# Constant matmuls on TensorE ahead of three stages of a vision tower with a routed feed-forward

## The chip, the cores and the metric

One core of one Trainium2 chip. The metric is device time in microseconds, the median of several runs.

## The reference, cut to what matters

```python
patches = _patchify(x)                                  # 64 images, 36 patches of 768
h = concat([cls, patches @ W.T + b], 1) + pos_embedding # 64 x 37 x 256
h = h + attention(layernorm(h))                         # 16 heads, feature map exp(...)
# routed feed-forward, on g = layernorm(h)
xn = g * rsqrt(mean(g * g) + EPS) * rms_w
scores = softmax(xn @ gate_w.T)                         # 8 experts
top1_idx, top1_score = argmax(scores), max(scores)
for e in range(E):
    y = silu(xn @ W1[e] + b1[e]) @ W2[e] + b2[e]
    out = where(top1_idx == e, y, out)
result = h + out * top1_score
```

## The kernel before

The 2368 tokens are 19 tiles of 128. Stage 1 embeds one tile at a time on TensorE: 18 matmuls of split (high and low) parts, and one that adds the table of position, class token and bias. Attention runs over 8 groups of images, and then a residual stage computes each token's routing logits. The routing itself is a chain of small VectorE steps; TensorE adds two products to it (ranks and totals) and then 19 products of one-hot tiles, which build the tables of token index and score for 26 expert slots. The expert stage gathers the rows of a slot by indirect DMA, and VectorE normalizes them into `x_sb`; TensorE transposes them and multiplies by the expert's W1 and W2. VectorE and ScalarE begin the expert stage only when the routing tables are complete and all expert weights have been loaded.

Of the kernel before, what the change touches and what calls it, by code (L numbers as in the profile page):

```python
# [19 lines left out]
F32 = mybir.dt.float32  # L20
F32R = mybir.dt.float32r
# [5 lines left out]
P = 128  # L27
# [34 lines left out]
def inside(i, n):  # L62
    return not isinstance(i, int) or 0 <= i < n

def after(eng, sem, count):

    if not isinstance(count, int) or count > 0:
        eng.wait_ge(sem, count)
# [10 lines left out]
def vit_kernel(nc, xin, w_all, Rm, tok_b, cls_tok, pos, small_d, bo, W1, b1, W2, b2, consts, ids, out):  # L80
    with ExitStack() as ctx:
# [3 lines left out]
        def sem(name):  # L85
            return ctx.enter_context(nc.semaphore(name))
# [29 lines left out]

        low = Region(0, 2 * EB)
        wemb_hi = low.put("wemb_hi", [P, KP, D], F32R)
        wemb_lo = low.put("wemb_lo", [P, KP, D], F32R)  # L120
        x_raw = [low.put(f"x_raw{p}", [P, KP + 1, P], F32) for p in range(2)]
# [38 lines left out]
        upper_r = top.put("upper_r", [P, P], F32R)  # L160
# [94 lines left out]
        def bk(i):  # L255
            return bank[i // 2][:, i % 2, :]
# [4 lines left out]

        s = {}
        for name in (
            "w_in0 w_in1 w_rest_in tab_in cst_in zeroed w_emb_hi w_emb_lo w_hi w_split tab_sum tab_hi tab_done blk_done rbd_zero r_in "
            "x_in0 x_in1 x_in2 x_in3 x_hi_ready x_lo_ready emb_half emb_mm h_ready bn_done var_ready std_ready rstd_ready xhat_ready "
            "xhat_T xn_hi_ready xn_lo_ready tail_zero bo_hi bo_ready "
            "v_mm q_mm k_mm v_ready q_hi_ready q_lo_ready sq_ready k_hi_ready k_lo_ready sk_ready fq_mm fk_mm "
            "qp_ready kp_ready pair_T pair_ready kv_mm kv_ready z_ready s_mm o_mm s_copied out_ready "
            "oh_ready ol_ready wo_mm h2_bn h2_mv h2_std h2_rstd h2_kept mr_saved g_ready h2_saved gate_done gT_mm gT_ready logits_mm "
            "rt rt_act rt_pe st_hot_ready hot_ready hot_mm payload_ready payload_pool gather_table tables "  # L270
            "wff_in bias_in "
            "gi_ready si_ready row_in0 row_in1 x_ready row_copied x_T xT_ready w1_a w1_b w2_hi_ready w2_lo_ready s1_mm pre_act act_ready act_hi_ready act_lo_ready s2_mm b2_added o_ready "
            "o_saved"
        ).split():
            s[name] = sem(name)
        S = type("S", (), s)
# [305 lines left out]
        def _(dve):  # L582
            V = nc.vector

            V.memset(tab[:].bitcast(F32), 0.0).then_inc(S.tab_done, 1)
            for h in range(2):
                dve.wait_ge(S.w_emb_hi, h + 1)
# [295 lines left out]
        def _(pe):  # L883
            def mm(o, lhsT, rhs, first, last):
                return nc.tensor.matmul(o, lhsT, rhs, start=first, stop=last, skip_group_check=True)  # L885

            def mm3(o, w, x, first, last):

                mm(o, w[1], x[0], first, False)
                mm(o, w[0], x[1], False, False)  # L890
                return mm(o, w[0], x[0], False, last)

            def project(g, which, pair):
                for m in range(KD):
                    for k in range(KD):
                        ins = mm3(bank[pair][:, m, 0:GC],
                                  (wq_hi[:, which, k, m * P:(m + 1) * P], wq_lo[:, which, k, m * P:(m + 1) * P]),
                                  (xn_hi[:, k, bass.ds(g * GC, GC)], xn_lo[:, k, bass.ds(g * GC, GC)]),
                                  k == 0, k == KD - 1)  # L900
                return ins

            def stage1(i, p):
                if inside(i, NT):
                    after(pe, S.h_ready, i - 1)
                    after(pe, S.bn_done, i - 1)
                    for k in range(KP):
                        if k % HB == 0:
                            pe.wait_ge(S.x_lo_ready, 2 * i + k // HB + 1)
                            if isinstance(i, int) and i == 0:  # L910
                                pe.wait_ge(S.w_emb_lo, k // HB + 1)
                        ins = mm3(bk(p)[:, 0:D], (x_hi[p][:, k, :], x_lo[p][:, k, :]),
                                  (wemb_hi[:, k, :], wemb_lo[:, k, :]), k == 0, False)
                        if k == HB - 1:
                            ins.then_inc(S.emb_half, 1)
                    if isinstance(i, int) and i == 0:
                        pe.wait_ge(S.tab_done, 2)
                    mm(bk(p)[:, 0:D], x_hi[p][:, KP, :], tab[:], False, True).then_inc(S.emb_mm, 1)
                if isinstance(i, int) and i == NT:
                    pe.wait_ge(S.w_split, 1)  # L920
                    pe.wait_ge(S.xn_lo_ready, -(-GC // P))
                    project(0, 2, 2).then_inc(S.v_mm, 1)
                if isinstance(i, int) and i == NT + 1:
                    pe.wait_ge(S.w_split, 2)
                    pe.wait_ge(S.bn_done, NT)
                    project(0, 0, 0).then_inc(S.q_mm, 1)
                j = i - 2
                if isinstance(j, int) and j == 0:
                    pe.wait_ge(S.cst_in, CST)
                if inside(j, NT):  # L930
                    pe.wait_ge(S.xhat_ready, j + 1)
                    after(pe, S.xn_lo_ready, j - 1)
                    for k in range(KD):
                        ins = nc.tensor.transpose(bk(2 + p)[:, k * P:(k + 1) * P], xhat[p][:, k * P:(k + 1) * P], ident)  # L934
                    ins.then_inc(S.xhat_T, 1)
            pipeline(pe, NT, 2, stage1)

# [131 lines left out]
            pe.wait_ge(S.rt, 7)  # L1070
            mm(bk(5)[:, 0:R], upper_r[:], onehot[:].rearrange("p e i -> p (e i)"), True, True)
            mm(bk(6)[:, 0:R], ones_r[:], onehot[:].rearrange("p e i -> p (e i)"), True, True).then_inc(S.rt_pe, 1)
            pe.wait_ge(S.payload_ready, 1)
            pe.wait_ge(S.payload_pool, 2)
            for i in range(NT):
# [6 lines left out]
            def x_T(t, p):  # L1082
                pe.wait_ge(S.x_ready, t + 1)
                after(pe, S.xT_ready, t)
                for k in range(KD):
                    ins = nc.tensor.transpose(bk(6)[:, k * P:(k + 1) * P], x_sb[:, k * P:(k + 1) * P], ident)  # L1086
                ins.then_inc(S.x_T, 1)

            def body4(i, p):
                q = 1 - p  # L1090
                if isinstance(i, int) and i == 2:
                    x_T(1, 1)
                t = i - 2
                if inside(t, NS):
                    pe.wait_ge(S.xT_ready, t + 1)
                    pe.wait_ge(S.w1_a, t + 1)
                    pe.wait_ge(S.w1_b, t + 1)
                    after(pe, S.pre_act, t - 1)
                    for f in range(KF):
                        for k in range(KD):  # L1100
                            ins = mm(bank[p][:, f // 4, f % 4 * P:(f % 4 + 1) * P], w1_s[p][:, k, f * P:(f + 1) * P],
                                     xT[p][:, k, :], k == 0, k == KD - 1)
                    ins.then_inc(S.s1_mm, 1)
                if inside(i - 1, NS) and not (isinstance(i, int) and i == 2):
                    x_T(i - 1, q)
                t = i - 3
                if inside(t, NS):
                    e = pe.value_load(e_tile[0:1, bass.ds(t, 1)], min_val=0, max_val=NE - 1)
                    after(pe, S.o_ready, t)
                    pe.wait_ge(S.act_ready, t + 1)  # L1110
                    for k in range(KF - KS):
                        c = KD * FF + k * D
                        mm(bk(7)[:, 0:D], act_f[q][:, k, :], wff[:, bass.ds(e, 1), c:c + D].rearrange("p a n -> p (a n)"),
                           k == 0, False)
                    pe.wait_ge(S.w2_lo_ready, t + 1)
                    pe.wait_ge(S.act_lo_ready, t + 1)
                    for k in range(KS):
                        ins = mm3(bk(7)[:, 0:D], (act_hi[q][:, k, :], act_lo[q][:, k, :]),
                                  (w2_hi[q][:, k, :], w2_lo[q][:, k, :]), False, k == KS - 1)
                    ins.then_inc(S.s2_mm, 1)  # L1120
            pe.wait_ge(S.tables, 1)
            pipeline(pe, NS, 3, body4)

# [52 lines left out]
```

## Time and profile before

| what | before |
|---|---|
| median of 3 runs | 477.31 us (477.01 to 478.1) |
| span of the profiled execution | 472.7 us |
| PE busy | 425.3 us (90%) |
| DVE busy | 308.7 us (65%) |
| ACT busy | 244.4 us (52%) |
| POOL busy | 177.7 us (38%) |
| mean granted TensorE clock | 0.958 |

The span runs from the first to the last instruction of one execution; no separate time of that execution is recorded, and the timed runs are other executions. PE is TensorE, DVE VectorE, ACT ScalarE and POOL GpSimd. The granted clock is given as a share of full speed.

### The profile page before, as it was taken

What the parts mean: (1) busy time and instruction counts of PE and PEld (TensorE: products, weight loads), DVE (VectorE), ACT (ScalarE), POOL (GpSimd) and SP (SyncE); (2) the same over time, 40 slices, a digit from 0 to 9 for tenths busy, and PEclk for the clock granted to TensorE, in tenths of its full rate; (3) what the DMA queues carried; (4) which work ended last, traced back from release to release, by engine and by line L of the source; (5) the groups of instructions that cost most, each with busy time, mean ns of one, the idle gap of its engine ahead of it and who ended that gap; (6) DMA issues with size and microseconds to landing.
All of it is one profiled execution on the core that took longest, in us unless ns stands there. A gap on an engine that the chain in (4) does not pass through costs nothing.

```text
span 472.7 us, 10180 instructions
## 1 busy us (share of the span) xinstructions
PE 425.3 (90%) x3255; PEld 401.0 (85%) x3256; DVE 308.7 (65%) x560; ACT 244.4 (52%) x443; POOL 177.7 (38%) x256
## 2 busy tenths in 40 slices
PE   3899979999999999988996248999999999999992
PEld 3899978889899899877896247999999999999981
DVE  3677894474474564555665827778778887877860
ACT  3655655353353353324554046667667666766740
POOL 3777810000000000101331244666676666667642
PEclk9999999999999999997998559999999999999997
DMA  8655219300000000007916930111111111111100
GB/s 295 219 161 189 79 48 383 104 1 0 2 0 0 0 0 0 0 1 276 346 46 106 343 109 13 32 36 45 39 34 33 35 33 33 40 37 34 22 2 0
DMA packets 22296, 37.56 MB, mean 79 GB/s; under 512 B 4957, under 2 KB 15731, under 8 KB 22020
## 3 DMA queue, kind: packets, MB, share of 16 engines
q1 hardware_dynamic: 19780, 31.44, 20.7%
q0 software_dynamic: 2496, 5.87, 4.4%
q8 instruction: 11, 0.18, 0.2%
q14 instruction: 9, 0.07, 0.0%
HBM read 32.36 MB, written 5.92 MB: 81 GB/s over the span
## 4 chain that ended last, share of the span: by engine, by line
PE 79%; DVE 10%; DMA 3%; issue 3%; POOL 2%; ACT 1%; SPq 1%; DVEq 1%; POOLq 0%
PE bank L885 73%; PE bank L968 3%; DMA tab_add<-tok_b 1%; DVE g_tok L719 1%; PE bank L1086 1%; PE bank L934 1%; PE bank L1000 1%; DMA out<-o_sb,si 1%; POOL payload L387 1%; DVE bn L708 1%; DVE wq_lo L632 1%; DMA row<-rows_scratch,gi 1%; DVE x_sb L874 1%; DVE xhat L620 1%; POOL act_lo L424 0%
## 5 line engine op out<-in xcount | busy, mean ns | idle before, releaser
L885 PE MATMUL bank<-xT,w_s 128*128 128x128 f32 x832 | 98.4, 277 | 0.0
L885 PEld LDWEIGHTS bank<-xT,w_s 128*128 128x128 f32 x832 | 96.6, 194 | 0.0
L380 POOL TENSOR_TENSOR ol<-outT,oh 128x256 fp32r<-128x256 f32 x19 | 14.3, 757 | 167.8 <-ACT oh L493 167.8
L424 POOL TENSOR_TENSOR act_lo<-act_f,act_hi 128x640 fp32r<-128x640 f32 x26 | 40.3, 1549 | 49.6 <-ACT act_hi L565 35.2
L849 DVE TENSOR_TENSOR act_f<-bank,b_c 128x1024 f32<-128x1024 f32 x26 | 31.8, 1224 | 26.2 <-PE bank L885 26.0
L369 POOL TENSOR_TENSOR x_lo<-x_raw,x_hi 128x384 fp32r<-128x384 f32 x38 | 39.2, 1053 | 18.5 <-ACT x_hi L446 16.5
L885 PE MATMUL bank<-wemb_hi,x_lo 128*128 128x256 f32 x114 | 35.3, 310 | 7.1 <-POOL x_lo L369 7.0
L885 PE MATMUL bank<-w_hi,act_lo 128*128 128x256 f32 x130 | 41.5, 320 | 0.0
L885 PE MATMUL bank<-wff,act_f 128*128 x156 | 38.2, 381 | 1.3 <-DVE o_sb L864 0.7
L853 DVE TENSOR_TENSOR w_lo<-wff,w_hi 128x1280 fp32r<-128x1280 f32 x26 | 38.5, 1481 | 0.0
L562 ACT ACTIVATE act_f<-act_f 128x1024 f32<-128x1024 f32 x26 | 27.6, 1062 | 20.7 <-DVE act_f L849 20.7
L557 ACT COPY w_s<-wff 128x1024 f32 x26 | 27.1, 1041 | 18.9 <-DMA wff<-W 18.9
L885 PE MATMUL bank<-w_hi,act_hi 128*128 128x256 f32 x130 | 36.7, 282 | 0.0
L885 PE MATMUL bank<-w_lo,act_hi 128*128 128x256 f32 x130 | 36.7, 282 | 0.0
L885 PEld LDWEIGHTS bank<-qp,kv_sb 128*128 128x128 f32 x256 | 35.3, 191 | 1.7
L551 ACT CAST w_hi<-wff 128x1280 fp32r x26 | 32.7, 1259 | 6.8 <-PE bank L885 5.6
L414 POOL DMA_INDIRECT out<-o_sb,si x26 | 29.4, 1129 | 13.4 <-issue 7.2
L885 PE MATMUL bank<-wemb_lo,x_hi 128*128 128x256 f32 x114 | 33.5, 294 | 0.0
L885 PE MATMUL bank<-wemb_hi,x_hi 128*128 128x256 f32 x114 | 33.5, 294 | 0.0
L572 ACT ACTIVATE xT<-bank,small 128x128 f32<-128x128 f32 x52 | 16.3, 364 | 33.1 <-PE bank L1086 33.1
L885 PE MATMUL bank<-qp,kv_sb 128*128 128x37 f32 x256 | 33.4, 260 | 0.0
L885 PE MATMUL bank<-xn_hi,wq_lo 128*128 (+1 forms) x96 | 31.1, 324 | 1.1 <-DVE blk L640 1.1
(195 smaller groups left out, 1105.7 us busy)
## 6 DMA issues: line engine op xcount, KB each, us to landing
wff<-W SPq DMA_DIRECT2D x16, 1024.0 KB, 12.5
x_raw<-xin SPq DMA_DIRECT2D x19, 448.0 KB, 3.8
rows_scratch<-h_tok SPq DMA_DIRECT2D x4, 512.0 KB, 5.0
w_raw<-w_all SPq DMA_DIRECT2D x1, 1024.0 KB, 9.2
b_bc<-b SPq DMA_DIRECT2D x1, 1024.0 KB, 9.3
w_raw<-w_all SPq DMA_DIRECT2D x2, 384.0 KB, 4.1
row<-rows_scratch,gi POOLq DMA_INDIRECT x26, 2.8
out<-o_sb,si POOLq DMA_INDIRECT x26, 2.4
```

Of the source, the lines that this page charges most:

```text
L369: nc.gpsimd.tensor_tensor(x_lo[p % 2][:, ks, :], x_raw[p][:, ks, :], x_hi[p % 2][:, ks, :].bitcast(F32), ALU.subtract).then_inc(S.x_lo_rea ...
L380: nc.gpsimd.tensor_tensor(ol[p][:], outT[:, :, bass.ds(i * P, P)], oh[p][:].bitcast(F32), ALU.subtract).then_inc(S.ol_ready, 1)
L414: nc.gpsimd.indirect_dma_start(out_rows, bass.IndirectOffsetOnAxis(ap=si[p][:, 0:1], axis=0), o_sb[:], None, bounds_check=T - 1, oob_is_er ...
L424: nc.gpsimd.tensor_tensor(act_lo[p][:], act_f[p][:, KF - KS:, :], act_hi[p][:].bitcast(F32), ALU.subtract).then_inc(S.act_lo_ready, 1)
L551: nc.scalar.copy(w2_hi[p][:].rearrange("p k d -> p (k d)"), wff[:, bass.ds(e, 1), W2S:].rearrange("p a n -> p (a n)")).then_inc(S.w2_hi_re ...
L557: nc.scalar.copy(w1_s[q][:, 0, :], wff[:, bass.ds(e, 1), 0:FF].rearrange("p a n -> p (a n)")).then_inc(S.w1_a, 1)
L562: nc.scalar.activation(act_f[p][:], act_f[p][:], ACT.Silu).then_inc(S.act_ready, 1)
L572: ins = nc.scalar.mul(xT[q][:, k, :], bk(6)[:, k * P:(k + 1) * P], rms_c[:, k:k + 1])
L849: V.tensor_tensor(act_f[p][:], bank[p][:].rearrange("p a (b t) -> p (a b) t", t=P), b1_c[:, bass.ds(e, 1), :].rearrange("p a k -> p (a k)" ...
L853: V.tensor_tensor(w2_lo[p][:].rearrange("p k d -> p (k d)"), wff[:, bass.ds(e, 1), W2S:].rearrange("p a n -> p (a n)"), w2_hi[p][:].rearra ...
L885: return nc.tensor.matmul(o, lhsT, rhs, start=first, stop=last, skip_group_check=True)
L968: ins = nc.tensor.transpose(o[:, (2 * c + m) * P:(2 * c + m + 1) * P], buf[:, m, 2 * j:2 * j + 2, :].rearrange("p b t -> p (b t)"), ident)
```

## The change

28 matmuls on a zeroed tile are put ahead of the first patch tile, 52 on the constant `upper_r` behind the routing's two products, and 36 ahead of the expert stage. All write bank 4 and nothing reads what they write. VectorE zeroes the new tile first of all.

```diff
         low = Region(0, 2 * EB)
+        warm = low.put("warm", [P, 2 * P], F32R)
...
+            V.memset(warm[:].bitcast(F32), 0.0).then_inc(S.warm_zero, 1)
             V.memset(tab[:].bitcast(F32), 0.0).then_inc(S.tab_done, 1)
...
+            def keep_busy(x, n):
+                for _ in range(n):
+                    mm(bk(4)[:, 0:x.shape[1]], x[:, 0:P], x[:], True, True)
+
+            pe.wait_ge(S.warm_zero, 1)
+            keep_busy(warm, 28)
 
             def stage1(i, p):
...
             mm(bk(6)[:, 0:R], ones_r[:], onehot[:].rearrange("p e i -> p (e i)"), True, True).then_inc(S.rt_pe, 1)
+            keep_busy(upper_r, 52)
             pe.wait_ge(S.payload_ready, 1)
             pe.wait_ge(S.payload_pool, 2)
             for i in range(NT):
...
+            keep_busy(upper_r, 36)
             pe.wait_ge(S.tables, 1)
             pipeline(pe, NS, 3, body4)
```

## Rows read from the trace of the kernel before

**Rows 1.** Timeline, start of the kernel: start, duration (us), instruction, idle before and releaser.

```profile
13.58 0.58 PE L885 MATMUL bank<-tab,x_hi 128*128 128x256 f32 x1 [2.40 <-DVE tab L601]
...
16.52 0.29 PE L885 MATMUL bank<-wemb_hi,x_lo 128*128 128x256 f32 x1
```

**Rows 2.** Timeline, from the one-hot products into the expert stage.

```profile
268.43 4.25 PE L885 MATMUL bank<-payload,sp_hot 128*128 128x78 f32 x19 [9.01 <-POOL payload L387]
...
276.63 1.04 ACT L557 COPY w_s<-wff 128x1024 f32 x1 [18.90 <-DMA wff<-W]
...
276.99 0.41 DVE L874 TENSOR_SCALAR x_sb<-row 128x256 f32<-128x256 f32 x1 [3.69 <-DMA row<-rows_scratch,gi]
...
279.79 8.73 PE L885 MATMUL bank<-xT,w_s 128*128 128x128 f32 x64
...
294.27 3.74 PE L885 MATMUL bank<-xT,w_s 128*128 128x128 f32 x32
```

**Rows 3.** Stretch table: stretch, length, busy us and instructions by engine, clock, DMA share, GB/s.

```profile
255.00:260.00 5.00, 2.11 (x10) 1.72 (x9) 2.89 (x11) 1.99 (x3) 0.00 (x0) 0.55 1.03 98
```

More of the change, by code:

```diff
@@ L263, in vit_kernel @@
         for name in (
-            "w_in0 w_in1 w_rest_in tab_in cst_in zeroed w_emb_hi w_emb_lo w_hi w_split tab_sum tab_hi tab_done blk_done rbd_zero r_in "
+            "w_in0 w_in1 w_rest_in tab_in cst_in zeroed w_emb_hi w_emb_lo w_hi w_split warm_zero tab_sum tab_hi tab_done blk_done rbd_zero r_in "
             "x_in0 x_in1 x_in2 x_in3 x_hi_ready x_lo_ready emb_half emb_mm h_ready bn_done var_ready std_ready rstd_ready xhat_ready "
```

## The prediction

> The added matmuls write a bank that nobody reads, so they can help only by raising TensorE's clock before work that bounds the kernel. I take the three places in turn.
>
> First tile: TensorE then waits for the embedding table. Its next matmul starts at 13.58 us, released by VectorE's table write [rows 1], which comes after a DMA. Finishing the tile sooner only lengthens that idle gap, and after it I expect the clock low again. The low-clock stretch from 13.58 to 16.52 us [rows 1] would shrink by at most half, 1.5 us. I count 0.1.
>
> Routing: the 19 one-hot products take 4.25 us at the low clock [rows 2]; 32 expert products at the high clock take 3.74 us, 0.117 each [rows 2]. At that pace 19 need 2.2 us, about 2 us less. But ScalarE's first weight copy waits until 276.63 us for the expert weights' DMA, and VectorE, which waits for the same loads, begins its first row at 276.99 [rows 2]. The earlier index table therefore moves the first row by at most 0.36 us. I count 0.3.
>
> First expert tile: 64 products take 8.73 us where twice 3.74 would be 7.48, so 1.25 us hang on the clock [rows 2]. The 36 matmuls, started near 271 and lasting 4.2 us at 0.117 each, end near 275; the products start at 279.79 with only transposes between. The clock was already falling between 255 and 260 us, with TensorE busy 2.11 of 5 us [rows 3]. So it has probably fallen again, and I count 0.3 of the 1.25.
>
> Sum: 0.1 + 0.3 + 0.3 is 0.7 us, 476.6 us.
>
> The strongest way to a slower kernel is that the clock rises late, the 52 matmuls at the 0.22 us of the low clock (4.25 over 19) run past 268.43 us and the 36 past the first row, which by 2 us of overrun gives 479.3 us.
>
> I predict 476.6 us, range 475.0 to 477.9; faster by over 0.2% 0.38, within 0.2% 0.48, slower by over 0.2% 0.14.

## The result and the profile after

The changed kernel takes 483.7 us (median of 6 runs, 481.49 to 484.28) against 477.16 us (6 runs, 474.87 to 478.11) for the kernel before, run beside it: a ratio of 1.014, interval 1.0111 to 1.0169. It is slower by 1.4%, about 6.5 us.

From the page of the kernel after: its busy times and the shares of the chain of work that ended last.

```profile
span 479.9 us, 10413 instructions
...
PE 451.1 (94%) x3371; PEld 426.6 (89%) x3372; DVE 308.6 (64%) x561; ACT 244.4 (51%) x443; POOL 177.8 (37%) x256
...
PE 84%; DVE 8%; issue 2%; DMA 2%; ACT 1%; POOL 1%; SPq 1%; DVEq 0%; POOLq 0%
```

TensorE is busy for 26 us more than before (425.3 us) and holds more of the chain (84% of the span in place of 79%). The busy times of VectorE, ScalarE and GpSimd have not changed by more than 0.1 us. The Trainium skill says in "Trainium Kernel Development and Optimization", Performance Expectations, that matmul busy time is a bad metric of how near a kernel is to its roofline, because matmuls are pipelined. This trace agrees that it is a bad metric, since TensorE's share rose from 90% to 94% while the kernel got slower, but for another reason: the added matmuls are work whose results nobody reads.

The counterpart of [rows 1], TensorE's timeline at the start of the kernel after: start, duration, instruction, idle before and releaser.

```profile
1.20 6.34 PE L887 MATMUL bank<-warm 128*128 128x256 f32 x28 [1.20 <-DVE warm L586]
...
7.63 0.28 PE L887 MATMUL bank<-wemb_hi,x_hi 128*128 128x256 f32 x1
...
13.90 0.38 PE L887 MATMUL bank<-tab,x_hi 128*128 128x256 f32 x1 [3.67 <-DVE tab L603]
...
17.64 0.29 PE L887 MATMUL bank<-wemb_hi,x_hi 128*128 128x256 f32 x1
```

The 28 matmuls did speed up the first tile: its matmuls take 0.28 us each and start 0.12 us apart, against 0.41 us each and 0.21 us apart in the kernel before. But the matmul that reads the table still starts only at 13.90 us, and the idle time before it grew from 2.40 to 3.67 us. From 14.24 to 17.64 us the matmuls are again long and 0.21 us apart.

The counterpart of [rows 2], the timeline of the kernel after from the routing's first product into the expert stage.

```profile
261.25 0.49 PE L887 MATMUL bank<-onehot,upper_r 128*128 128x152 f32 x1 [2.27 <-DVE onehot L760]
...
261.75 11.28 PE L887 MATMUL bank<-upper_r 128*128 128x128 f32 x52
...
269.43 1.45 POOL L388 TENSOR_TENSOR payload<-st_hot,t 128x494 fp32r<-128x494 f32 x1
...
272.83 4.21 PE L887 MATMUL bank<-payload,sp_hot 128*128 128x78 f32 x19
...
276.84 7.92 PE L887 MATMUL bank<-upper_r 128*128 128x128 f32 x36
...
281.45 1.05 ACT L558 COPY w_s<-wff 128x1024 f32 x1 [21.17 <-DMA wff<-W]
281.45 0.41 DVE L876 TENSOR_SCALAR x_sb<-row 128x256 f32<-128x256 f32 x1 [3.78 <-DMA row<-rows_scratch,gi]
...
284.56 0.65 PE L1096 MATMUL bank<-cst,x_sb 128*128 128x128 f32 x2
...
286.47 9.34 PE L887 MATMUL bank<-xT,w_s 128*128 128x128 f32 x64
...
301.46 3.74 PE L887 MATMUL bank<-xT,w_s 128*128 128x128 f32 x32
```

The payload is complete at 270.88 us (269.43 + 1.45), yet the one-hot products that read it start at 272.83, right behind the 52 constant matmuls. The first row is in `x_sb` at 281.86, yet its transposition starts at 284.56, right behind the 36. Neither of the two has idle time in front of it: TensorE is not waiting, it is still working through the constants.

The counterpart of [rows 3], the stretches behind it: length, busy us of PE, PEld, DVE, ACT and POOL with their instructions, granted clock, DMA share, GB/s.

```profile
265.00:270.00 5.00, 5.00 (x25) 5.00 (x25) 4.86 (x12) 0.00 (x0) 2.60 (x2) 0.50 0.96 361
270.00:275.00 5.00, 5.00 (x26) 5.00 (x25) 3.06 (x4) 0.00 (x0) 0.88 (x1) 0.50 1.06 386
275.00:280.00 5.00, 5.00 (x25) 5.00 (x25) 0.59 (x5) 0.00 (x0) 1.93 (x5) 0.50 0.68 227
280.00:285.00 5.00, 5.00 (x25) 4.81 (x24) 1.31 (x3) 1.05 (x1) 2.06 (x4) 0.50 0.21 53
285.00:290.00 5.00, 4.19 (x20) 4.01 (x20) 1.11 (x2) 4.64 (x7) 0.30 (x1) 0.50 0.09 26
```

```profile
261.25 23.51 PE bank L887 x109
```

109 matmuls in a row from the routing's first product on, 88 of them constants, with no other engine between them.

### The profile page after: what moved, and what is told of

The parts are those of the page before. It is cut to its first block, busy times and chain, and to the rows that moved or that the text cites. A ratio compares the mean times of both kernels' runs of the same rounds, so it can differ in the third digit from the quotient of the medians.

```text
span 479.9 us, 10413 instructions
## 1 busy us (share of the span) xinstructions
PE 451.1 (94%) x3371; PEld 426.6 (89%) x3372; DVE 308.6 (64%) x561; ACT 244.4 (51%) x443; POOL 177.8 (37%) x256
## 4 chain that ended last, share of the span: by engine, by line
PE 84%; DVE 8%; issue 2%; DMA 2%; ACT 1%; POOL 1%; SPq 1%; DVEq 0%; POOLq 0%
PE bank L887 78%; PE bank L977 3%; DMA tab_add<-tok_b 1%; PE bank L1096 1%; DVE g_tok L721 1%; PE bank L1009 1%; PE bank L943 1%; DVE wq_lo L634 1%; DVE bn L710 1%; DVE xhat L622 0%; DMA out<-o_sb,si 0%; DVE x_sb L876 0%; DVE w_lo L855 0%; DVE h_tok L610 0%; DVE xn_lo L628 0%
```

## The experiments

Theory A: the constant matmuls of the routing run at the low clock all the time, and TensorE works through its instructions in the program's order, so the 52 and the 36 delay work that is ready. Theory B: the loss comes from elsewhere, above all from the 28 matmuls, since the changed kernel's trace was already 2.5 us late when the routing began (261.25 against 258.71 us). The four kernels were run on one chip beside the kernel before (475.98 us, 25 runs, 472.7 to 478.01). The expected times below were written down while 477.16 us was the time of the kernel before; three of the four medians lie below the ranges given there. Taken times 477.16 us, the four measured ratios give 477.5, 482.3, 477.3 and 476.0 us, all inside them.

**Only the 28 matmuls.**

```diff
-            keep_busy(upper_r, 52)
...
-            keep_busy(upper_r, 36)
```

> Only the 28 matmuls ahead of the first patch tile; the 52 and the 36 are taken out. Theory A (the time is lost where the 52 and the 36 stand in TensorE's queue in front of work that is ready): the 28 cost what the trace of the changed kernel shows behind the first tiles, at most about 0.5 us, so 477 to 478 us, and the routing takes its old time (one-hot products to first expert product 11.4 us). Theory B (the 28 matmuls put the clock's falls elsewhere, since the changed kernel was already 2.5 us late when the routing began, and the rest follows from that lateness): 479.5 us or more.

Measured: 476.85 us, ratio 1.0008 (0.9974 to 1.0043). TensorE's timeline:

```profile
261.23 0.49 PE L887 MATMUL bank<-onehot,upper_r 128*128 128x152 f32 x1 [2.27 <-DVE onehot L760]
...
270.95 4.24 PE L887 MATMUL bank<-payload,sp_hot 128*128 128x78 f32 x19 [9.02 <-POOL payload L388]
```

The routing takes its old time and the one-hot products wait for the payload again. Theory B falls: the 28 alone cost nothing that these runs can tell from zero, though this trace too reaches the routing at 261.23 us.

**The 52 and the 36 without the 28.**

```diff
-            pe.wait_ge(S.warm_zero, 1)
-            keep_busy(warm, 28)
```

(the zeroed tile and its semaphore are left out as well)

> The 52 and the 36 matmuls alone, without the 28 and their zeroed tile. Theory A: the 52 end about 1.9 us after the payload is ready and the 36 about 2.6 us after the first row, so 4.5 us or somewhat more, 481.5 to 483 us; the granted clock stays 0.50 from the routing into the expert stage. Theory B: about 479 us or less, since most of the loss is tied to the 28.

Measured: 480.69 us (4 runs, 478.13 to 483.34), ratio 1.0108 (1.0049 to 1.0168). TensorE's timeline with ScalarE's first weight copy:

```profile
258.76 11.28 PE L885 MATMUL bank<-upper_r 128*128 128x128 f32 x52
...
269.83 4.21 PE L885 MATMUL bank<-payload,sp_hot 128*128 128x78 f32 x19
...
273.85 7.92 PE L885 MATMUL bank<-upper_r 128*128 128x128 f32 x36
...
276.29 1.04 ACT L557 COPY w_s<-wff 128x1024 f32 x1 [19.02 <-DMA wff<-W]
...
283.47 8.77 PE L885 MATMUL bank<-xT,w_s 128*128 128x128 f32 x64
```

The constants take as long as in the changed kernel, and most of its loss is there (4.7 of 6.5 us), though this trace begins the routing at 258.25 us, as early as the kernel before.

This trace also settles another rival. In the changed kernel ScalarE's first weight copy, released by the DMA of the experts' weights, starts 20.20 us after the routing's first product, where it was 17.92 in the kernel before, so late weights could have held up the expert stage. Here the copy starts after 18.04 us, and the first expert product still comes 25.22 us after the routing's first product, as in the changed kernel.

**Fewer of them: 34 and 18, without the 28.**

```diff
-            keep_busy(upper_r, 52)
+            keep_busy(upper_r, 34)
...
-            keep_busy(upper_r, 36)
+            keep_busy(upper_r, 18)
```

> As the run without the 28, with 34 in place of the 52 and 18 in place of the 36, so that at the low clock's 0.217 us each they take 7.4 and 3.9 us and end before the payload (9.0 us after the routing's products) and before the first row. Theory A: the loss is gone, 476.5 to 478 us, and the one-hot products start when the payload is ready. Rival (the constant matmuls hurt by being there at all: by keeping the clock at 0.50, or by their instructions and accesses): a good part of the loss stays, 479 us or more.

Measured: 475.86 us, ratio 1.0003 (0.9969 to 1.0037).

```profile
258.49 7.43 PE L885 MATMUL bank<-upper_r 128*128 128x128 f32 x34
...
267.71 4.24 PE L885 MATMUL bank<-payload,sp_hot 128*128 128x78 f32 x19 [1.79 <-DVE payload L817]
...
271.75 4.08 PE L885 MATMUL bank<-upper_r 128*128 128x128 f32 x18
...
276.83 0.66 PE L1092 MATMUL bank<-cst,x_sb 128*128 128x128 f32 x2 [0.99 <-DVE x_sb L874]
...
279.07 9.08 PE L885 MATMUL bank<-xT,w_s 128*128 128x128 f32 x64
```

and one of its stretches:

```profile
260.00:265.00 5.00, 5.00 (x25) 5.00 (x25) 4.66 (x19) 0.00 (x0) 0.87 (x1) 0.50 1.00 375
```

The clock is as low as in the changed kernel (0.50 from 260 to 280 us) and the constants are still there, but the loss is gone once they end before the payload and before the first row: TensorE idles 1.79 us for the payload again and 0.99 us for the row. So it is the overrun that costs, and not the constants' presence.

**The same 52 and 36, each over 256 columns, without the 28.**

```diff
-                    mm(bk(4)[:, 0:x.shape[1]], x[:, 0:P], x[:], True, True)
+                    mm(bk(4)[:, 0:2 * P].rearrange("p (a c) -> p a c", a=2), x[:],
+                       x[:, None, :].broadcast_to([P, 2, P]), True, True)
```

> As the run without the 28, with the same 52 and 36 matmuls and the same weights, each over 256 columns in place of 128 (the constant read twice). Theory A with its reason (the 128-column constant matmuls are spaced 0.217 us at the low clock and never raised it, while patch products of 256 columns, also spaced 0.21 us, were followed by a rise): the clock rises while the 52 run, the spacing falls to 0.12 us, they end near the payload, the 19 one-hot products take about 2.3 us and the 36 about 4.3 us, so 475.5 to 478.5 us. Rival (the clock stays low in this stretch whatever the constants are, for instance because of the weights' loading by DMA): the same loss as with 128 columns, 481.5 to 483 us.

Measured: 475.62 us, ratio 0.9976 (0.9944 to 1.0009). TensorE's timeline with VectorE's first row and ScalarE's first weight copy, and the stretches:

```profile
259.22 8.18 PE L885 MATMUL bank<-upper_r 128*128 128x256 f32 x52
...
268.46 3.44 PE L885 MATMUL bank<-payload,sp_hot 128*128 128x78 f32 x19 [1.06 <-DVE payload L817]
271.70 6.82 PE L885 MATMUL bank<-upper_r 128*128 128x256 f32 x36
...
276.37 0.41 DVE L874 TENSOR_SCALAR x_sb<-row 128x256 f32<-128x256 f32 x1 [3.85 <-DMA row<-rows_scratch,gi]
276.85 1.05 ACT L557 COPY w_s<-wff 128x1024 f32 x1 [19.12 <-DMA wff<-W]
...
278.36 0.38 PE L1093 MATMUL bank<-cst,x_sb 128*128 128x128 f32 x2
...
279.79 7.31 PE L885 MATMUL bank<-xT,w_s 128*128 128x128 f32 x64
...
294.30 3.73 PE L885 MATMUL bank<-xT,w_s 128*128 128x128 f32 x32
```

```profile
259.00:263.00 4.00, 4.00 (x20) 4.00 (x20) 3.30 (x17) 0.00 (x0) 0.00 (x0) 0.50 0.85 237
263.00:270.00 7.00, 5.81 (x47) 5.52 (x47) 6.89 (x11) 0.00 (x0) 3.48 (x2) 0.99 1.05 390
270.00:277.00 7.00, 7.00 (x35) 7.00 (x35) 1.55 (x8) 0.15 (x1) 2.93 (x6) 0.51 0.69 231
277.00:290.00 13.00, 10.16 (x85) 9.51 (x84) 8.33 (x11) 10.08 (x14) 4.51 (x7) 1.00 0.05 14
290.00:294.00 4.00, 4.00 (x19) 3.72 (x18) 2.05 (x3) 1.79 (x2) 1.87 (x2) 0.57 0.13 37
```

Up to 263 us the clock is at 0.50 and these matmuls run at the old spacing (the first 11 take 2.43 us, 0.22 each). From 263 to 270 us it is at 0.99, and the 52 are done in 8.18 us in place of 11.28. The loss is gone here as well, so the rival, that the clock stays low in this stretch whatever the constants are, falls. What the expectation had for the work behind them was not reached: 3.44 us in place of 2.3 for the one-hot products, and 6.82 in place of 4.3 for the 36, since the clock fell again near 270 us (0.51 from 270 to 277). The 36 so ended after the first row was in `x_sb` (276.78 us), whose transposition starts only at 278.36, right behind them.

All six traces on one scale: us from the start of the routing's first product (the first line gives its own start) to the start of the first one-hot product, of VectorE's first row, of the first expert product and of the third tile's expert products. Each is a difference of two starts in the timelines.

| | before | after | 28 alone | 52 + 36 | 34 + 18 | 52 + 36, 256 columns |
|---|---|---|---|---|---|---|
| routing's first product | 258.71 | 261.25 | 261.23 | 258.25 | 257.98 | 258.71 |
| first one-hot product | 9.72 | 11.58 | 9.72 | 11.58 | 9.73 | 9.75 |
| first row | 18.28 | 20.20 | 18.37 | 20.15 | 18.29 | 17.66 |
| first expert product | 21.08 | 25.22 | 21.17 | 25.22 | 21.09 | 21.08 |
| third tile's products | 35.56 | 40.21 | 35.44 | 39.65 | 35.85 | 35.59 |

In the kernels with 52 and 36 matmuls of 128 columns the first overrun adds 1.86 us and the second brings it to 4.14; in the others the first expert product comes at most 0.09 us later than before. By the third tile the changed kernel is 4.65 us behind, since its clock rose late in the first expert products as well (9.34 us in place of 8.73). From there to the end both traces take 178.4 us.

## Why the prediction was wrong

The kernel became slower, 483.7 us against 477.16, where 476.6 us had been forecast, with a change of at most 0.2% as the likeliest outcome. The main cause is that the 88 constant matmuls behind the routing's products never raised TensorE's clock: they ran at 1.2 GHz, about 0.22 us each (11.28 us for 52, 7.92 for 36), and ended only after the work behind them was ready, while TensorE takes its instructions in the program's order (the 109 matmuls from the routing's first product on follow each other for 23.51 us without a wait for another engine). From the routing's first product to the third expert tile the changed kernel takes 4.65 us more (40.21 against 35.56 us). Without the 28 matmuls at the start the loss stays, 480.69 us against 475.98; with 34 and 18 in place of 52 and 36, still at 1.2 GHz, it is gone, 475.86 us. It is also gone, 475.62 us, with the same 52 and 36 matmuls over 256 columns in place of 128, where the clock rose while the 52 ran.

- *The step that failed: "The 36 matmuls, started near 271 and lasting 4.2 us at 0.117 each".* In its sum the prediction took it that the 52 raise the clock, and priced the one-hot products and the 36 behind them at the high clock. In the changed kernel the granted clock was 0.50 in each 5 us stretch from 265 to 290 us, in most of them with TensorE busy for 5.00 of 5.00 us, and the 36 started at 276.84 us and took 7.92 (0.22 each). What should have been asked is what the same lines cost if the clock doesn't rise: 52 at 0.22 us are 11.4 us, and in the kernel before the one-hot products could start 9.7 us after the routing's first product.
- *The way to a slower kernel was named and mis-sized.* The prediction named both overruns, the 52 past the time at which the one-hot products could start and the 36 past the first row, as 2 us together, and gave a slower kernel a chance of 0.14. They came to 4.14 us: 1.86 us in front of the one-hot products, and 2.28 more in front of the first expert products. The two add up, because the index table and with it the first row wait for the one-hot products. Another 0.5 us came behind them, as the clock rose late in the first expert products (9.34 us in place of 8.73).
- *First tile: a gain of next to nothing was right.* The prediction counted 0.1 us, since TensorE waits for the embedding table after that tile whenever it is done. The tile did run at the high clock, but the table's matmul came at 13.90 us in place of 13.58. The slow stretch behind it, which was to shrink by up to 1.5 us, ended at 17.64 in place of 16.52 us. With the 28 matmuls alone the kernel took 476.85 us, a ratio of 1.0008 (0.9974 to 1.0043).
- *Routing bounded by the experts' weights: not borne out.* The prediction took ScalarE's first weight copy for the moment before which VectorE's first row cannot come, and so allowed at most 0.36 us. With the constants widened to 256 columns the clock did rise, and the 19 one-hot products took 3.44 us in place of 4.25 (2.2 had been counted on). The first row then came 0.62 us earlier, released by its own gather, and 0.48 us ahead of that copy (276.37 against 276.85 us). So the copy's start does not mark that moment, and in this trace the row waited for its gather and not for the weights. The first expert product did not come earlier at all (21.08 us after the routing's first product in both), since the 36 wide constants ended late too.
- *First expert tile: the price was near, the gain didn't stay.* The prediction put 1.25 us on the clock in the first 64 expert products and counted 0.3 of it. The kernel with constants of 256 columns ran them at the high clock in 7.31 us in place of 8.73, a gain of 1.42 us. Then the clock was low from 290 to 294 us (0.57 in that stretch), and the third tile's products began 35.59 us after the routing's first product against 35.56 before. So this gain was given back before the third tile; the whole kernel took 475.62 us, a ratio of 0.9976 (0.9944 to 1.0009).

Left open is the rest of the loss. Of the 6.5 us measured, 4.65 are found behind the routing's first product. The two traces themselves differ by 7.2 us (479.9 against 472.7), and the rest of that lies ahead of it: the changed kernel's trace reached that product 2.54 us later. Of this, 0.52 us is there when attention begins (its first matmul starts at 72.08 in place of 71.56 us), and 1.63 us comes with a low clock from 72 to 76 us (0.56 and 0.58 in its two halves, 1.00 in the kernel before). This is the second half in the kernel before, and then in the kernel after:

```profile
74.00:76.00 2.00, 2.00 (x11) 1.63 (x10) 0.00 (x0) 0.85 (x2) 0.00 (x0) 1.00 1.09 384
```

```profile
74.00:76.00 2.00, 2.00 (x9) 1.69 (x8) 0.00 (x0) 0.19 (x1) 0.00 (x0) 0.58 1.11 382
```

The trace with the 28 matmuls alone has a fall there as well, and the four traces without them have none. But the 25 runs of the kernel before, which have no such matmuls, differ by as much among themselves: the fastest took 472.7 us with a mean granted clock of 0.958, the slowest 478.01 us with 0.949. With the 28 alone the time changed by -0.3% to +0.4%. Whether they cause that fall, or it comes and goes by itself, isn't settled.

## What to carry to other kernels

Price matmuls that are only there to raise the clock at the low clock first: here TensorE ran them in the program's order, so they have to be done before the real work is ready, even if the clock never rises. Then look in the trace whether the clock rose during them, and whether what was gained is still there a tile later. Where the work behind waits for a DMA or another engine anyway, as for the embedding table here, a faster clock has little to give. And do not take the start of one engine's first instruction for the arrival of data that another engine waits for as well: with the constants over 256 columns VectorE's first row ran 0.48 us ahead of the weight copy that was to bound it.

## What the runs showed of the hardware

A busy TensorE did not always bring the high clock. With 52 constants of 128 columns, 19 one-hot products and 36 more constants in a row, the granted clock stayed at 0.50. With the same 52 over 256 columns it read 0.50 from 259 to 263 us and 0.99 from 263 to 270. At the low clock the wide ones cost about the same: the first 11 took 2.43 us, 0.22 each, against 11.28 / 52 = 0.217 us for one of 128 columns. The Trainium skill says in "TensorE: Matmul & The Clock Gate", Part 1, that the throttled state is the default and activity releases it. The run with 256 columns agrees (0.99 from 263 us on). The one with 128 columns does not, if activity is read as the profile's busy time, which was 5.00 of 5.00 us at 0.50; why the two differ is open. In the run with 256 columns the clock fell again near 270 us, while the one-hot products ran, and the 36 constants behind them took 6.82 us, most of it at 0.51.

The column of the granted clock is no guide at the start of the kernel. In the kernel before it reads 1.00 from 6 to 10 us:

```profile
6.00:10.00 4.00, 3.03 (x14) 3.03 (x15) 1.47 (x2) 1.19 (x2) 1.87 (x2) 1.00 1.00 354
```

Yet 14 products in 3.03 us are 0.22 us each, and products of the same shape start 0.12 us apart from 16.65 us on. From 14 to 16 us the column reads 1.00 in the kernel before and 0.50 in the kernel with the 52 and 36 but without the 28, though both run 11 matmuls there with TensorE busy for 2.00 of 2.00 us. At the start the spacing of equal matmuls is what to read.
